# A semaphore per group for the indirect row stores of a graph attention kernel, in place of one for all

## The diff under test

Each indirect store of the last part signals the semaphore of its group, one of 19, and the two stores of the border rows signal a semaphore of their own; before, all 193 signalled one semaphore. At the end POOL waits on these 20 semaphores one after the other, where it waited once for the sum. The stores, their order and the waits ahead of them stay as they are.

```diff
--- before.py
+++ after.py
@@ -409,7 +409,8 @@
         s_closeps = sem("s_closeps")
         s_mx3 = sem("s_mx3")
         s_shift3 = sem("s_shift3")
-        s_scat = sem("s_scat")
+        s_scat = [sem(f"s_scat{t}") for t in range(NG3)]
+        s_fixscat = sem("s_fixscat")
         s_single_scat = sem("s_single_scat")
         s_softmax = sem("s_softmax")
         s_between = sem("s_between")
@@ -619,22 +620,29 @@
 
             largest = pool.to_reg(N - 1)
 
-            def store_rows(idx, of):
+            def store_rows(idx, of, done):
                 nc.gpsimd.indirect_dma_start(out, bass.IndirectOffsetOnAxis(ap=idx, axis=0), of, None,
-                                             bounds_check=largest, oob_is_err=False).then_inc(s_scat, 16)
-
+                                             bounds_check=largest, oob_is_err=False).then_inc(done, 16)
+
+
+            scattered = []
             for t, (c0, n) in enumerate(GROUPS3):
                 k, _ = block_of(t)
                 if t in (T0[1], NG3 - 1):
 
                     f = 0 if t == T0[1] else 1
                     pool.wait_ge(s_fixs, f + 1)
-                    store_rows(fix_idx[:, f:f + 1], fix_rows[f][:])
+                    store_rows(fix_idx[:, f:f + 1], fix_rows[f][:], s_fixscat)
+                scattered.append(0)
                 for i, (c, m) in enumerate(UNITS3[t]):
                     pool.wait_ge(s_row, FIRST3[t] + i + 1)
                     for j in range(max(c0 + c, POOL0), c0 + c + m):
-                        store_rows(scat_idx[:, j:j + 1], base[:, j, :])
-            pool.wait_ge(s_scat, 16 * (C - POOL0 + 2))
+                        store_rows(scat_idx[:, j:j + 1], base[:, j, :], s_scat[t])
+                        scattered[t] += 1
+            pool.wait_ge(s_fixscat, 32)
+            for t, n in enumerate(scattered):
+                if n:
+                    pool.wait_ge(s_scat[t], 16 * n)
 
         @block.scalar
         def _(act):
```

## The program it belongs to

```python
def reference(x, src, dst, edge_attr, W1, b1, W2s, b2s, W2d, b2d, attn):
    h = relu(layernorm(x))                                   # 100000 x 32
    en = (h @ W2s + b2s).reshape(n, 2, 32)[src]              # 25000 edges, 2 heads
    ev = (h @ W2d + b2d).reshape(n, 2, 32)[dst]
    e = sum(leaky_relu(en + ev, 0.2) * attn, -1)
    ee = exp(e - segment_max(e, dst)[dst])
    alpha = ee / max(segment_sum(ee, dst)[dst], 1e-9)
    msg = softmax(en * edge_attr * alpha, -1)
    g = segment_sum(msg, dst).sum(heads)
    return x + (h + g) @ W1 + b1
```

## Where the time went without the edit

| What | Before |
|---|---|
| median of 3 runs | 738.42 us (737.2 to 738.47) |
| profiled execution, its own time | 736.91 us |
| its span, first to last instruction | 735.3 us |
| POOL busy | 552.3 us (75%) |
| DVE busy | 493.4 us (67%) |
| PE busy | 309.3 us (42%) |
| ACT busy | 182.7 us (25%) |
| DMA, mean of the span | 58 GB/s |

### Its profile

The page is one execution under the profiler, slowest core; times in us unless marked ns, Lnnn a source line. Parts: engine busy times, 40 slices in busy tenths (PEclk is TensorE's granted clock), DMA queues, the critical chain, the costliest instruction groups (busy, mean ns, idle before and its releaser), DMA issues.

```text
span 735.3 us, 9266 instructions
## 1 busy us (share of the span) xinstructions
PE 309.3 (42%) x1873; PEld 251.3 (34%) x1873; DVE 493.4 (67%) x789; ACT 182.7 (25%) x278; POOL 552.3 (75%) x583
## 2 busy tenths in 40 slices
PE   0014575675556465364617184854131131121340
PEld 0014554654354454253516164643010110111340
DVE  1765598988858883878477776774867767767400
ACT  0221133223124241424242324232121121121100
POOL 6777777777777777777777777777777777677777
PEclk9998677967767977696959677876555555555555
DMA  2896424324132313232221302120000000000000
GB/s 40 255 253 59 125 72 126 70 70 126 14 76 64 97 44 70 70 69 70 70 70 15 98 14 70 15 40 8 8 9 11 12 13 13 11 12 12 13 13 11
DMA packets 29011, 42.45 MB, mean 58 GB/s; under 512 B 16098, under 2 KB 25444, under 8 KB 25696
## 3 DMA queue, kind: packets, MB, share of 16 engines
q10 hardware_dynamic: 6118, 23.08, 10.5%
q0 software_dynamic: 18464, 8.89, 8.5%
q1 hardware_dynamic: 4370, 9.88, 5.6%
HBM read 26.40 MB, written 16.05 MB: 58 GB/s over the span
## 4 chain that ended last, share of the span: by engine, by line
POOL 60%; issue 21%; DVE 11%; PE 5%; ACT 3%; DMA 1%; POOLq 0%; DVEq 0%
POOL ends L557 45%; POOL out_dram L623 14%; PE ps_b L869 1%; PE ps_s L904 1%; DVE ends L1270 1%; DVE ends L1298 1%; DVE esum L1275 1%; PE ps_te L862 1%; DVE er L1260 1%; ACT ends L738 1%; DVE ps_few L1258 1%; ACT ends L731 1%; ACT ut L744 1%; PE ps_om L816 0%; PE ps_te L837 0%
## 5 line engine op out<-in xcount | busy, mean ns | idle before, releaser
L623 POOL DMA_INDIRECT out_dram<-ends,scat_idx x191 | 186.3, 975 | 60.9 <-issue 60.3
L557 POOL DMA_INDIRECT ends<-in_x_dram,dst_idx x196 | 185.1, 945 | 59.8 <-issue 59.8
L557 POOL DMA_INDIRECT ends<-in_x_dram,src_idx x188 | 178.2, 948 | 59.3 <-issue 57.0
L837 PE MATMUL ps_te<-ident,xce 128*128 128x128 f32 x98 | 27.4, 434 | 146.7 <-DVE xce L1145 129.9
L816 PE MATMUL ps_om<-w_blocks,htm 128*125 128x128 f32 x400 | 78.4, 324 | 0.0
L837 PEld LDWEIGHTS ps_te<-ident,xce 128*128 128x128 f32 x98 | 17.4, 216 | 153.9 <-DVE xce L1145 132.3
L1110 DVE TENSOR_TENSOR xm<-ps_om,xm 125x512 f32<-125x512 f32 x50 | 33.4, 687 | 54.1 <-PE ps_om L816 54.1
L816 PEld LDWEIGHTS ps_om<-w_blocks,htm 128*125 128x125 f32 x400 | 66.8, 211 | 0.0
L862 PE MATMUL ps_te<-ident,ends 128*128 128x128 f32 x49 | 15.7, 394 | 117.2 <-ACT ends L738 112.1
L803 PE MATMUL ps_tm<-ident,xcm 125*128 125x125 f32 x200 | 35.8, 309 | 46.9 <-DVE xcm L1102 35.9
L862 PEld LDWEIGHTS ps_te<-ident,ends 128*128 128x128 f32 x49 | 7.3, 189 | 121.7 <-ACT ends L738 115.1
(11 more groups left out here) (203 smaller groups left out, 808.5 us busy)
## 6 DMA issues: line engine op xcount, KB each, us to landing
ends<-in_x_dram SPq DMA_DIRECT2D x1024, 0.1 KB
out_dram<-xm ACTq DMA_DIRECT2D x12, 896.0 KB
out_dram<-ends SPq DMA_DIRECT2D x640, 0.1 KB
xm<-in_x_dram ACTq DMA_DIRECT2D x9, 896.0 KB
er<-in_edge_attr_2x_dram SPq DMA_DIRECT2D x1, 3696.0 KB
ends<-in_x_dram,dst_idx POOLq DMA_INDIRECT x196, 2.5
out_dram<-ends,scat_idx POOLq DMA_INDIRECT x191, 2.1
ends<-in_x_dram,src_idx POOLq DMA_INDIRECT x188, 2.4
```

Of the source, the lines that this page charges most:

```text
L557: nc.gpsimd.indirect_dma_start(ends[:, side, j, :], None, x, bass.IndirectOffsetOnAxis(ap=idx[:, j:j + 1], axis=0)).then_inc(done, 16)
L623: nc.gpsimd.indirect_dma_start(out, bass.IndirectOffsetOnAxis(ap=idx, axis=0), of, None, bounds_check=largest, oob_is_err=False).then_inc( ...
L837: t = nc.tensor.transpose(ps_te[:, o * EP:(o + 1) * EP], flat(xce[:, side, c + a * G:c + (a + 1) * G, :]), ident[0:EP, 0:EP])
```

## Forecast, written ahead of the run

The prediction took POOL's queue of indirect DMAs to bound the kernel from first gather to end. 0 us for 193 stores, 0 to 1 us for added waits and nothing removed gave 738.4 us, 8 times in 10 between 736.4 and 740.4 us.

## Timing with the edit

The kernel needs nearly the same time, 0.34% less.

The kernel after takes 735.89 us (median of 9 runs) against 738.47 us before: the ratio is 0.9966, with a 95% interval of 0.9955 to 0.9976, so it is faster by about 2.5 us. One of the 9 runs after, 747.11 us at a lower granted clock (0.598 against about 0.70), is left out of the ratio.

What follows compares the result with a forecast made beforehand.

Steps and rivals of the forecast that it cites:

- POOL's queue of indirect DMAs sets the end: From the first gather to the end, POOL's queue bounds the kernel; waits for DVE's rows come to only 0.6 us.
- Between one store and the next lies 0.3 us: In the last part a store takes 0.97 us and its issue 0.30 us, about 245 us for 193 stores.
- A shared semaphore costs a store nothing, as the gathers with one for each group show the same gap: In the last part, no gain or loss per store: gathers and stores are issued with the same 0.30 us gap.
- The first store, with the semaphore at zero, isn't shorter than the last, so the count doesn't matter: Argued against stores getting 0.02 us shorter each, 4 us over 193 in the last part; chance of faster 0.07.
- The 19 added waits cost 0 to 1 us: At the end of POOL's program, about 1.1 us stand open to pass met waits before the last store lands.
- way to 743 us: At POOL's end each met wait costs 0.30 us, 20 take 6 us, 1.1 us of them hidden; chance of slower 0.10.
- the sum: Whole kernel: 0 us for 193 stores, 0 to 1 us for the waits, nothing removed, so 738.4 us again.

## Looking back

### Why the prediction was wrong

The prediction said that the change would do nothing that can be measured, 738.4 us, 8 times in 10 between 736.4 and 740.4 us; the kernel after takes 735.89 us.

**The main cause.** With one semaphore for all stores, POOL stops once, ahead of the 114th indirect store: 3.93 us pass from the start of store 113 to that of store 114, where 1.28 us are usual, so 2.65 us are lost. With a semaphore for each group this stop is gone, and the measured gain is 2.6 us (738.47 - 735.89). Runs show what the stop hangs on. With the first 40 stores on another semaphore it moved to store 154, 40 later, and the time stayed (ratio 0.9993). With stores 110 to 113 alone on another semaphore it vanished, and the whole gain was there (735.26 us, ratio 0.9963). With only store 113 moved the idle time was 1.67 us in place of 2.96 us, and half the gain was there (736.39 us, ratio 0.9982). With two semaphores in turn it was 1.66 us (736.44 us, ratio 0.9975). In all six traces that have the stop, store 114 (or 154) starts 3.90 to 3.93 us after the start of the last store on one semaphore; where two share the stores, it is the one whose last store was the earlier. The reading that fits all of these is a drain: with 113 stores out, POOL wants something back, and a semaphore gives it back only when the last store issued on it is 3.9 us old. With one semaphore for all, that is the store issued just before; with one for each group, the older groups are long past it, and nothing is waited for. Landing alone doesn't end the stop: a store lands 2.1 us after its start by the profile, and with two semaphores in turn the last store on one of them, started at 627.63 us, would by that have landed before store 114 was due at about 630.2 us, yet POOL stood until 631.53 us.

What POOL wants back is not in the trace. Figures of the Trainium skill fit the number 113: "SBUF — State Buffer" (section "SBUF size: 192, 224, or 256?") reserves 16 KiB in each partition for the descriptor rings that GpSimd writes, and "DMA: Bandwidth & Descriptors" has 16 bytes for a descriptor ("Terms") and 9 read and 9 write descriptors for each engine in a 1 MiB transfer to 128 partitions ("The descriptor swizzle").
**Step by step.**

- *POOL's queue of indirect DMAs sets the end.* Right: POOL no longer stands still for 2.65 us, and the time falls by 2.6 us.
- *Between one store and the next lies 0.3 us.* Wrong, and this is the step that failed. The idle time ahead of the stores was 60.9 us in 191 pieces, and the longest was 3.0 us. The 3.0 us stood in the row that the prediction rested on, and the prediction took every gap for the usual one. In the kernel after, 192 pieces come to 58.6 us: the 2.3 us between the two sums are the one stop, less one piece of 0.30 us that the kernel after has more.
- *A shared semaphore costs a store nothing, as the gathers with one for each group show the same gap.* This compared the usual gap with the usual gap. It is right for the usual gap, 0.30 us before and after, and the median store takes 972 ns in both. But the cost is no price for each store; it falls due once. The 384 gathers show no such stop (their longest idle time under "issue" is 0.3 us). They already have what the change gives the stores, a semaphore for each group, of 32 at most; that this is why is argued, as no run put them on one semaphore.
- *The first store, with the semaphore at zero, isn't shorter than the last, so the count doesn't matter.* The ends of the list can't show an event in its middle. Nor is it the value of one semaphore that matters: with 109 stores on the shared semaphore there was no stop, with 57 and 56 on two in turn there was one of 1.66 us. What matters is how many stores are out in all, and how old the last one on each semaphore is.
- *The 19 added waits cost 0 to 1 us.* Right, they cost nothing that shows: 2.5 us from the start of the last store to the end of the span before and after, and 738.28 us (ratio 0.9997, 0.9987 to 1.0008) with 19 waits alone added to the kernel before. The forecast's way to 743 us, 0.30 us for each wait, has no support.

So the sum had its terms right but one: the change in what the 193 stores take, put at 0 us, was -2.65 us.

**What stays open.** How the 113 depends on the rows of a DMA, and what fills the 1.8 us between a store's landing (2.1 us after its start) and the restart (3.9 us after it), was not tried. That no gathers counted among the 113 is inferred from the place of the stop. With two semaphores in turn, a drain that gives back one semaphore's 56 stores alone would stop a second time ahead of store 170; the trace has no second stop, so the other 57 were given back without one, and how is not shown.

### What to carry to other kernels

In a row of equal gaps look for the single longest one, in the column "longest" or on the timeline, before taking the mean as the price of each. Where GpSimd issues more than 113 indirect DMAs of 128 rows on one semaphore, as here, try several semaphores in blocks: with blocks of 8 or 12 columns there was no stop. Two in turn left half of it, because the last store on either was less than 3.9 us old when store 114 was due. Waits at the end on semaphores that were met long ago cost nothing that could be measured here.

### What the runs showed of the hardware

- POOL issued 113 indirect stores of 128 rows at 0.3 us from one to the next, and stopped ahead of the 114th; this was so in five traces with all stores, or all but one, on one semaphore or with two in turn, and 40 stores later where the first 40 had another semaphore.
- In these six traces the stop ended 3.90 to 3.93 us after the start of the last store on one semaphore, of two the one whose last store was the earlier, while a store lands 2.1 us after its start (median).
- The profile puts this stop (2.96 us in the kernel before) under "issue", as time in which the engine waited for nothing that it shows.
